# A graph-attention and mixture-of-experts kernel: fewer waits on TensorE, router terms on one weight load, the expert bias as one float32r product of 24 rows

## The edit

It does three things.

Waits: in TensorE's order, waits on semaphores are left out or stand only for the first batch or group. Tiles wait at k = 0 and k = 12 of 16 for fewer semaphores, where they waited for two at k = 0, 4, 8 and 12.

Router: the high and low halves of the router weights lie side by side (`rwb`, 16 columns). A block's 6 products of 8 columns become 2 of 16 columns (x high) and 2 of 8 (x low); VectorE adds the two halves of the result.

Bias: `combine` is written three times side by side (24 columns). After the turn ScalarE copies the 24 rows twice, once plain and once as float32r with a sign, and VectorE combines them into rows high, low, high. b2 is laid out once as high, high, low. The bias is then one float32r product of 24 rows for each block.

```diff
-        b2_sb = sb("b2_sb", [NE, D])
-        rwh, rwl = (sb(n, [P, KC, NE], F32R) for n in ("rwh", "rwl"))
+        b2_sb = sb("b2_sb", [3 * NE, D], F32R)
+        rwb = sb("rwb", [P, KC, 2 * NE], F32R)
+        rwh, rwl = rwb[:, :, 0:NE], rwb[:, :, NE:2 * NE]
...
+            cT = lambda g: xTl[0:3 * NE, (g + 1) % 2, 0, :]
...
 # VectorE
-                        v.tensor_copy(lg[0:Q, 0:n, :], ob1[0:Q, 0:n * NE].rearrange("p (b e) -> p b e", e=NE)).then_inc(S["lgc"], 1)
+                        v.tensor_reduce(lg[0:Q, 0:n, :], ob1[0:Q, 0:2 * n * NE].rearrange("p (b t e) -> p b e t", t=2, e=NE), AX, ALU.add).then_inc(S["lgc"], 1)
...
-                        v.tensor_tensor(o1, o1, o2, ALU.add).then_inc(S["cm"], 1)
+                        v.tensor_tensor(cmb[0:Q, u, 0:n, :].rearrange("p b (t e) -> p b t e", e=NE), o1.unsqueeze(2).to_broadcast(thrice),
+                                        o2.unsqueeze(2).to_broadcast(thrice), ALU.add).then_inc(S["cm"], 1)
...
+                    def split_weights(g):
+                        w = size(g) * Q
+                        dve.wait_ge(S["cc"], 2 * (g + 1))
+                        if g > 0:
+                            dve.wait_ge(S["yb"], TC(g - 1, len(parts(g - 1)) - 1))
+                        v.scalar_tensor_tensor(cT(g)[:, 0:w], cF[:, 0:w], inner[:, 0:1], cT(g)[:, 0:w], ALU.mult, ALU.subtract).then_inc(S["cs"], 1)
...
                             experts(p, s0 + k)
+                            if s0 + k == 2:
+                                split_weights(p)
...
 # TensorE: d_of_edges
-                            pe.wait_ge(fld[b % RING], fetched(b))
-                            pe.wait_ge(S["otc"], b + 1)
                             if b > 0:
-                                pe.wait_ge(S["arg"], b)
-                                pe.wait_ge(S["msg"], QUADS * b)
                                 pe.wait_ge(S["oh"], QUADS * b - 1)
+                            else:
+                                pe.wait_ge(S["otc"], 1)
 # chain
                         elif k == 5:
-                            pe.wait_ge(S["x1m"], b + 1)
                             pe.wait_ge(S["oh"], QUADS * b + 1)
...
                         elif k == 9:
-                            pe.wait_ge(S["rho"], b + 1)
                             pe.wait_ge(S["oh"], QUADS * b + 2)
 # aggregate
-                        if k % 4 == 0:
-                            pe.wait_ge(S["msg"], QUADS * b + q + 1)
-                            pe.wait_ge(S["oh"], QUADS * b + q + 1)
-                        if k == 0 and b > 0:
-                            pe.wait_ge(S["rs"], b)
+                        if k == 0:
+                            if b > 0:
+                                pe.wait_ge(S["rs"], b)
+                            else:
+                                pe.wait_ge(S["oh"], QUADS - 1)
+                        elif k == 12:
+                            pe.wait_ge(S["oh"], QUADS * b + QUADS)
 # output(g, e, 1)
                             if e == 0:
-                                pe.wait_ge(S["cc"], g + 1)
-                            else:
+                                pe.wait_ge(S["cc"], 2 * (g + 1))
+                            elif last < 2:
                                 pe.wait_ge(S["ya"], YC(g, e - 1, 1))
 # prepare, here s == 29; s == 11, 13, 17 and 35 likewise lose one wait or two
-                            pe.wait_ge(S["xk"], NC_(g))
                             if part == 0:
-                                after_output(now, 4)
-                                pe.wait_ge(S["x1"], TC(g, len(parts(g)) - 1))
+                                if g > 0:
+                                    after_output(now, 4)
+                                else:
+                                    pe.wait_ge(S["xk"], NC_(g))
 # router, s == 35
-                                t = exact(ob1[0:Q, i * NE:(i + 1) * NE], [(xTh[:, u, k, cols], xTl[:, u, k, cols]) for k in range(KC)],
-                                          [(rwh[:, k, :], rwl[:, k, :]) for k in range(KC)])
+                                for k in range(KC):
+                                    T.matmul(ob1[0:Q, 2 * i * NE:2 * (i + 1) * NE], xTh[:, u, k, cols], rwb[:, k, :], start=k == 0, stop=False)
+                                for k in range(KC):
+                                    t = T.matmul(ob1[0:Q, 2 * i * NE:(2 * i + 1) * NE], xTl[:, u, k, cols], rwb[:, k, 0:NE], start=False, stop=k == KC - 1)
 # weights
-                        after_output(g - 1, 7 - behind(g) // 6)
-                        pe.wait_ge(S["lgc"], g + 1)
                         pe.wait_ge(S["cm"], g + 1)
                         for i in range(size(g)):
-                            t = T.transpose(ob1[0:NE, i * Q:(i + 1) * Q], cmb[0:Q, g % 2, i, :], ident[0:Q, 0:Q])
+                            t = T.transpose(ob1[0:3 * NE, i * Q:(i + 1) * Q], cmb[0:Q, g % 2, i, :], ident[0:Q, 0:Q])
 # bias
-                        pe.wait_ge(S["cc"], g + 1)
+                        pe.wait_ge(S["cs"], g + 1)
                         pe.wait_ge(S["ya"], YC(g, 0, 1))
...
-                            t = T.matmul(ob1[0:Q, j * D:(j + 1) * D], cT[:, i * Q:(i + 1) * Q], b2_sb[:, :], start=True, stop=True)
+                            t = T.matmul(ob1[0:Q, j * D:(j + 1) * D], cT(g)[:, i * Q:(i + 1) * Q], b2_sb[:, :], start=True, stop=True)
 # ScalarE: weights
-                        A.copy(cT[:, 0:size(g) * Q], ob1[0:NE, 0:size(g) * Q]).then_inc(S["cc"], 1)
+                        A.copy(cF[:, 0:w], ob1[0:3 * NE, 0:w]).then_inc(S["cc"], 1)
+                        A.activation(cT(g)[:, 0:w], ob1[0:3 * NE, 0:w], ACT.Copy, scale=sign[:, 0:1]).then_inc(S["cc"], 1)
```

More of the change, by code:

```diff
@@ L616, in gnn_ffn_kernel @@
             oT = s2("oT", [P, 2, KC, Q])
-            cT = oT[0:NE, :, :, :].rearrange("p b k c -> p (b k c)")[:, 0:GB * Q]
+            b2raw, b2low = xn[0:3 * NE, 0, :], xn[0:3 * NE, 1, :]
+            cF = oT[0:3 * NE, :, :, :].rearrange("p b k c -> p (b k c)")[:, 0:GB * Q]
+            inner, sign = (s2(n, [3 * NE, 1]) for n in ("inner", "sign"))
+            last3, keep2 = (s2(n, [3 * NE, 1]) for n in ("last3", "keep2"))
             EVEN = GB * Q + GB * Q % 2
@@ L620, in gnn_ffn_kernel @@
             xTl = s2("xTl", [P, 2, KC, EVEN], F32R)
+            b2high = xTh[0:3 * NE, 0, 0, 0:D]
+            cT = lambda g: xTl[0:3 * NE, (g + 1) % 2, 0, :]
             hT = s2("hT", [P, 2, KC, GB * Q])
@@ L636, in gnn_ffn_kernel @@
             wt = s2("wt", [P, GB, 2])
-            cmb = s2("cmb", [P, 2, GB, NE])
-            cmb2 = s2("cmb2", [P, GB, NE])
+            cmb = s2("cmb", [P, 2, GB, 3 * NE])
+            cmb1, cmb2 = (s2(n, [P, GB, NE]) for n in ("cmb1", "cmb2"))
             S = {n: sem(n) for n in (
                 "lk init am zr otc D e eT x1m X CC CBp rho rT arg wm sc al oh msg rs agg ev "
-                "w1c w1l on tt oc pj x1 va sq xk tu uh ul rt lgc dif exr cm ct cc yb yd yi h1 gl y2 ya st tops").split()}
+                "w1c w1l on tt oc pj x1 va sq xk tu uh ul rt lgc dif exr cm ct cc cs b2 yb yd yi h1 gl y2 ya st tops").split()}
             W1AT = 33
@@ L645, in gnn_ffn_kernel @@
             assert (NB - 1 - W1AT) * ROW >= NE * KC * D
-            ld_w1, ld_ffn = sem("ld_w1"), sem("ld_ffn")
+            ld_w1, ld_ffn, ld_b2 = sem("ld_w1"), sem("ld_ffn"), sem("ld_b2")
             fld = [sem(f"fld{r}") for r in range(RING)]
@@ L715, in _ @@
                             sp.dma_start(wout_sb[:, :, :], W_out.rearrange("(k p) n -> p k n", p=P)).then_inc(ld_ffn, 16)
-                            sp.dma_start(b2_sb[:, :], b2).then_inc(ld_ffn, 16)
+                            for j in range(3):
+                                sp.dma_start(xn[j * NE:(j + 1) * NE, 0, :], b2).then_inc(ld_b2, 16)
                             with nc.allow_non_contiguous_dma(reason="biases by partition"):
@@ L960, in combine @@
                             dve.wait_ge(S["ct"], g - 1)
-                        o1, o2 = cmb[0:Q, u, 0:n, :], cmb2[0:Q, 0:n, :]
+                        o1, o2 = cmb1[0:Q, 0:n, :], cmb2[0:Q, 0:n, :]
                         ids = iotaR[0:Q, 0:NE].unsqueeze(1).to_broadcast([Q, n, NE])
@@ L966, in combine @@
                               v.tensor_tensor(o2, o2, wt[0:Q, 0:n, 1:2].to_broadcast([Q, n, NE]), ALU.mult))
-                        v.tensor_tensor(o1, o1, o2, ALU.add).then_inc(S["cm"], 1)
+                        thrice = [Q, n, 3, NE]
+                        v.tensor_tensor(cmb[0:Q, u, 0:n, :].rearrange("p b (t e) -> p b t e", e=NE), o1.unsqueeze(2).to_broadcast(thrice),
+                                        o2.unsqueeze(2).to_broadcast(thrice), ALU.add).then_inc(S["cm"], 1)
                     def begin_y(g):
@@ L1037, in low_w1, with split_b2 @@
                         v.tensor_tensor(w1l[:, e, :, :], w1raw[:, e, :, :], w1h[:, e, :, :], ALU.subtract).then_inc(S["w1l"], 1)
+                    def split_b2():
+                        dve.wait_ge(ld_b2, 16 * 3)
```

(59 more changed lines are left out.)

## The program it belongs to

```python
# N=6250 nodes, D=256, E=100000 edges sorted by dst, H=4 heads of 64, 8 experts, top 2
h = einsum('ni,hid->nhd', layernorm(x), W)
e = leaky(h[src]@a_src + h[dst]@a_dst)                 # per edge and head
alpha = exp(min(e - segment_max(e, dst)[dst], 20.0))
msg = alpha / (segment_sum(alpha, dst)[dst] + 1e-8) * h[src]
x = x + segment_sum(msg, dst).reshape(N, 256) @ W_out
t = layernorm(x)
logits = t @ router_w.T                                # [N, 8]
rw, re = top_k(softmax(logits), 2);  rw = rw / max(sum(rw), 1e-12)
combine = zeros(N, 8) with rw at re
x = x + t + sum over e of combine[:, e:e+1] * (gelu(t @ w1[e] + b1[e]) @ w2[e] + b2[e])
```

## The kernel as it stood

| | before |
|---|---|
| time, median of 3 runs | 1543.26 us (1542.12 to 1544.17) |
| span of the profiled execution | 1540.1 us |
| time of the profiled execution itself | not listed apart; the runs took 1542.12 to 1544.17 us |
| PE busy (x instructions) | 1407.5 us, 91% (7327) |
| PEld busy | 1141.6 us, 74% |
| DVE busy | 1098.5 us, 71% |
| ACT busy | 980.3 us, 64% |
| POOL busy | 835.1 us, 54% |
| PE's share of the chain that ended last | 74%, "issue" 6% |

### Profiler output for the unedited kernel

How to read it: one execution, slowest core, us unless ns; L and a number is a source line. 1 busy time by engine, 2 the same in 40 slices (tenths; PEclk the granted TensorE clock), 3 DMA queues, 4 the chain that set the end, 5 groups by cost and what they waited for, 6 DMA issues and landing times.

```text
span 1540.1 us, 29587 instructions
## 1 busy us (share of the span) xinstructions
PE 1407.5 (91%) x7327; PEld 1141.6 (74%) x7327; DVE 1098.5 (71%) x3031; ACT 980.3 (64%) x2505; POOL 835.1 (54%) x886
## 2 busy tenths in 40 slices
PE   5925775999999999999999999999999999999998
PEld 4813454788888888888888887878787878787887
DVE  6726765677777777777777787877777777777543
ACT  3714554576767676766667676767676767676732
POOL 1347777665666666565656565656565656561000
PEclk9966867799999999999999999999999999999999
DMA  9564654434343434343434343434434343473000
GB/s 221 145 193 121 193 146 118 128 99 124 107 126 105 125 104 125 104 120 111 117 112 118 114 117 113 117 111 115 114 106 124 102 129 99 133 90 59 1 17 18
DMA packets 89788, 174.83 MB, mean 114 GB/s; under 512 B 22455, under 2 KB 56049, under 8 KB 89593
## 3 DMA queue, kind: packets, MB, share of 16 engines
q0 software_dynamic: 40448, 111.89, 28.1%
q1 hardware_dynamic: 48071, 60.77, 13.2%
q10 hardware_dynamic: 1106, 0.27, 0.1%
HBM read 159.24 MB, written 14.43 MB: 113 GB/s over the span
## 4 chain that ended last, share of the span: by engine, by line
PE 74%; issue 6%; DVE 5%; POOL 4%; ACT 4%; ACTq 1%; DMA 1%; DVEq 0%; POOLq 0%
PE agg_ps L1117 24%; PE ob L1192 20%; PE hb L1146 15%; POOL ring L740 4%; PE kbank L1079 3%; PE ob L1223 2%; PE ob L1146 2%; PE ob L1258 2%; PE ob L1198 1%; ACT acc L1336 1%; DVE ring L848 1%; PE kbank L1095 1%; ACT agg_ps L1339 1%; PE kbank L1094 1%; DVE oh L785 1%
## 5 line engine op out<-in xcount | busy, mean ns | idle before, releaser
L740 POOL DMA_INDIRECT ring<-table,srcE x832 | 803.0, 965 | 504.3 <-PE agg_ps L1117 264.8
L1117 PE MATMUL agg_ps<-ring,oh 128*128 128x260 f32 x1664 | 550.9, 424 | 19.8 <-ACT agg_ps L1339 10.3
L1336 ACT COPY acc<-agg_ps x831 | 307.7, 370 | 188.1 <-PE agg_ps L1117 120.4
L1192 PE MATMUL ob<-w_sb,hT 128*125 128x256 f32 x1600 | 408.4, 380 | 1.6
L1339 ACT COPY agg_ps<-zc 128x260 f32 x832 | 314.6, 378 | 98.6 <-ACT acc L1336 3.2
L1117 PEld LDWEIGHTS agg_ps<-ring,oh 128*128 128x128 f32 x1664 | 292.2, 199 | 86.7 <-issue 55.2
L1192 PEld LDWEIGHTS ob<-w_sb,hT 128*125 128x125 f32 x1600 | 295.8, 188 | 52.7 <-issue 9.6
L848 DVE TENSOR_TENSOR ring<-ring,kbank 128x1024 f32<-128x1024 f32 x208 | 244.7, 1213 | 50.3 <-ACT ring L1358 50.1
L1368 ACT ACTIVATE hT<-hb,b_sb 128x375 f32<-128x375 f32 (+1 forms) x272 | 154.0, 566 | 146.0 <-PE hb L1146 145.1
L983 DVE SCALAR_TENSOR_TENSOR y<-ob,cmb,y 125x256 f32<-125x256 f32 x400 | 188.9, 475 | 46.7 <-PE ob L1192 43.1
L1146 PE MATMUL hb<-xTh,w1l 128*128 128x376 f32 (+1 forms) x544 | 186.3, 423 | 0.0
(11 more groups left out here) (271 smaller groups left out, 1376.8 us busy)
## 6 DMA issues: line engine op xcount, KB each, us to landing
OT<-relb_d SPq DMA_DIRECT2D x52, 512.0 KB
ring<-table,srcE POOLq DMA_INDIRECT x832
y<-in_x_dram SPq DMA_DIRECT2D x50, 125.0 KB
out_dram<-y SPq DMA_DIRECT2D x50, 125.0 KB
table<-hrow SPq DMA_DIRECT2D x25, 227.5 KB
acc<-in_x_dram SPq DMA_DIRECT2D x2, 1568.0 KB
acc<-in_L_ffn_w_dram SPq DMA_DIRECT2D x1, 2048.0 KB, 14.3
w_sb<-in_L_ffn_w_dram SPq DMA_DIRECT2D x1, 2048.0 KB
```

The source lines that it names most:

```text
L740: pool.indirect_dma_start(out=rings[b % RING][:, k, :], out_offset=None, in_=table[:, :], in_offset=bass.IndirectOffsetOnAxis(ap=srcE[:, t ...
L1117: T.matmul(aggf[:, bass.ds(bank_of[k // 8][k % 8], ROW)], oh[:, (4 * b + q) % OHQ, k % 4, :], rings[b % RING][:, k, :], start=False, stop= ...
L1192: t = T.matmul(o[0:Q, 0:D], hT[:, e % 2, f, cols], w2_sb[:, e, f, :], start=f == 0, stop=f == KC - 1)
L1336: A.copy(accf[:, bass.ds(row_of[h][k % 8], ROW)], aggf[:, bass.ds(closed[h][k % 8], ROW)]).then_inc(S["ev"], 1)
```

## A guess before measuring

The prediction took TensorE to bound the main stage. From 1543 us it took 18 (router), 18 (bias) and 23 (waits) and added 10 back, giving 1494 us, range 1468 to 1520.

## Measured

Run time went down by 1.7%.

| | before | changed |
|---|---|---|
| median | 1542.69 us | 1516.64 us |
| lowest to highest | 1542.07 to 1544.17 us | 1514.91 to 1517.90 us |
| ratio to before | | 0.9832, 95% interval 0.9818 to 0.9846 |
| span profiled | 1540.1 us | 1513.6 us |
| PE busy (x instructions) | 1407.5 us (7327) | 1381.5 us (7177) |

The change saves 26.1 us, 1.7%. This lies inside the stated range, but the forecast gain was 49 us. PE's busy time fell by 26.0 us, about what the time fell. The gain lies in the main stage: from the first turn of the `combine` weights on TensorE to the last it is 1213.5 us before (296.9 to 1510.4 us from the span's start) and 1188.3 us in the changed kernel (296.0 to 1484.3), 25.2 us less.

A forecast was written before the change was run, and what follows sets the result against it.

The forecast's parts named there:

- 18 us for the router: Router products in each group: 18 become 12, each paced by its weight load of 189 ns, saving 18 us in all.
- 18 for the bias's slots: Bias products on TensorE: single float32r passes cut 1.22 and 0.62 us to 0.4 and 0.2, saving 18 us.
- 23 for the waits: Waits in TensorE's order, seen as gaps marked "issue": dropping them regains 16 + 7 = 23 us; the least certain term.
- The 10 us taken back: Loss set against the savings: 5 us for added ScalarE and VectorE work, 5 for other waits the faster TensorE meets.
- 5 us for the second ScalarE copy and the added VectorE work: Copy ahead of the first group output on the second bank, VectorE's 375-column pass: most hides, 5 us lost.
- The 0.3 us a batch: Waits dropped from TensorE's per-batch work: 0.3 us regained in each of 52 batches, 16 us.
- The 7 us for the groups' waits: Waits dropped from the groups' work, such as before the transposes: 0.4 us regained a group, 7 us.

## Review

### Why the prediction had the direction right and the gain twice too large

The kernel became 26.1 us faster, 1542.7 to 1516.6 us. The main cause is that TensorE, busy for 197 of 200 us in the main stage before and after, has less to do there: six router products fewer in each group of three blocks, bias products in one float32r pass in place of a float32 product of two records, and fewer waits that stand before its products. Applied alone, the router's part gave 12.1 us, the bias 9.2 us (16 us of shorter slots, less 6.8 us of new waits) and the waits 8.5 us. That TensorE bounds this stage and that what leaves it comes off the time was right; PE's busy time fell by 26.0 us.

The forecast had 18 us for the router, 18 for the bias's slots and 23 for the waits, less 10 for added work and new waits, 49 in all. The step that failed most is the term for the waits, 14.5 us too large; the router's was 5.9 us too large and the bias's 2. The 10 us taken back were 3.2 too many. This makes 19.2 of the 22.9 us that are missing; the other 3.7 us are the difference between the parts alone and together. That the time still lay in the range of 1468 to 1520 us, 3.4 us from its slow end, is owed to the width of the range.

**The router, 18 us forecast, 12.1 measured.** The step priced a product by the length of its weight load record, 0.19 us. The products follow each other faster than that. The timeline of PE in the kernel before shows what a product takes, from one start to the next:

```profile
897.88 0.36 PE L1146 MATMUL ob<-rwh,xTl 128*125 128x8 f32 x2
898.10 0.36 PE L1146 MATMUL ob<-rwl,xTh 128*125 128x8 f32 x2
```

Two products take 0.22 us, one 0.11 us. Six fewer in each of 17 groups are 6 x 0.11 x 17 = 11 us. In the changed kernel a product of 16 columns is no slower than one of 8:

```profile
884.34 0.36 PE L1282 MATMUL ob<-rwb,xTl 128*125 128x8 f32 x2
884.56 0.36 PE L1280 MATMUL ob<-rwb,xTh 128*125 128x16 f32 x2
884.78 0.36 PE L1282 MATMUL ob<-rwb,xTl 128*125 128x8 f32 x2
```

So the number of columns does not set the pace. What both have alike is the load of 125 columns of weights; that it sets the pace, at 0.11 us and not at the record's 0.19, is argued and not shown. The Trainium skill, page "TensorE: Matmul & The Clock Gate", section "LDWEIGHTS (loading the stationary operand)", gives a load as the number of columns over 1.2, in ns; for 125 columns that would be 104 ns as an estimate. The pace in this trace, 0.11 us, agrees.

**The bias, 18 us forecast for its slots, 16 measured, 9.2 left.** The slots on TensorE shrank by 1.22 - 0.59 = 0.63 us and 0.62 - 0.30 = 0.32 us a group, 16 us over 17 groups. That it came close has some luck in it: with slots of 0.4 and 0.2 us, as forecast, the difference is 1.24 us a group, and the forecast wrote 1.1. Against this stood 5 us for the second ScalarE copy and the added VectorE work, most of which was said to hide; here 6.8 us came back. Between the turn of the weights and the next tiles, ScalarE also has to clear the bank of each tile. In one group of the changed kernel (timeline, PE and ScalarE) this ends too late:

```profile
454.06 0.38 ACT L1377 COPY acc<-agg_ps  x1 [2.32 <-issue]
454.55 0.38 ACT L1380 COPY agg_ps<-zc 128x260 f32 x1
...
455.06 0.70 PE L1148 MATMUL agg_ps<-ring,oh 128*128 128x260 f32 x2 [0.32 <-ACT agg_ps L1380]
```

From 350 to 1400 us these waits rose from 4.0 to 10.8 us with the bias alone, 6.8 us, and 16 - 6.8 is the 9.2 us that the bias brought; with an interval of 2 us to either side, the close agreement is luck. That ScalarE's copies cost waits was shown by their count: with a third copy, to a place that nobody reads, the wait was 16.8 us, with two 10.9, and with one, VectorE reading PSUM in place of it, 5.8 (repeated: 10.4 with two, 7.0 with one). With one copy left the wait is still 1.8 to 3.0 us above the 4.0 of the kernel before. The shorter bias products, behind which TensorE asks for the next bank sooner, are a likely reason; it was not tested. ScalarE is busy for only 65% of the span. Its share of busy time did not tell that at this place it has no slack. It stands idle for 2.32 us, marked "issue", ahead of the copy before that clearing, where its order has loads of registers, and in the kernel before for 1.80 us at the same place; that these loads turn 0.56 us of copy into a late bank is argued from the order and was not tested.

**The waits, 23 us forecast, 8.5 measured.** The 0.3 us a batch was nearly twice too large: with the per-batch waits dropped alone the kernel was 8.7 us faster, 0.17 us for each of 52 batches. The 7 us for the groups' waits was nothing: with those dropped alone the ratio was 0.9999, with 0.9991 to 1.0008. The forecast took a gap before the transposes, 0.97 us from tile to transposes, for the cost of wait instructions, as it was marked "issue". It was a wait for VectorE's accumulation, and that wait stays in the changed kernel, where the distance is 0.93 us: the ten gaps sum to 3.6 us before and to 3.3 us with the groups' waits dropped, now with VectorE as releaser. What the per-batch waits cost shows on the side of the weight loads: PEld's "issue" idle ahead of the tiles fell by 9.8 us when they went, and by nothing when the groups' waits went. That a wait costs time where it holds back such a load fits this; no run tested it apart.

**The 10 us taken back.** Its direction was right. One part, waits for ScalarE's cleared banks, was 6.8 us. Whether router and bias also take from each other (21.3 us as a sum, 17.6 together) is within their intervals.

**A version that beats both.** With ScalarE's plain copy gone, VectorE reading the turned weights from PSUM and its pass one step earlier, the kernel took 1510.45 us where the changed one, run beside it, took 1515.96 us, and 1513.08 us at another time, a ratio to the kernel before of 0.9798 (0.9783 to 0.9813) and 0.9811 (0.9797 to 0.9824).

### What to carry to other kernels

Price a short product by the distance between starts, not by the length of its record or of its load. Before counting on a removed wait, ask which of several waits at one place came last: here the others, before the transposes, were worth nothing, and "issue" hid the one that counted. When work moves to an engine that is 65% busy, look at what that engine does next for the bounding engine: here one ScalarE copy of 0.5 us a group more came with 3.4 to 5.9 us more of idle TensorE over some 14 groups.

### What the runs showed of the hardware that was not expected

The granted TensorE clock fell in stretches in which TensorE was never idle. With every router product made twice, 36 products of 8 columns in a row, the pace went from 0.11 to 0.21 us a product after about 2.5 us, and the two stretches of ten microseconds around it had granted clocks of 0.81 and 0.85. With a tile's product and six hidden products of 376 columns between the two sets of 18, some groups kept 1.00 and others fell to 0.84 with the same order of work. The 18 products in a row of the kernel before, and the 12 of the changed one, did not lower it: both kernels read 1.00 from 300 to 1480 us. But it can fall behind 18 in a row. With the waits alone dropped from the kernel before, the clock fell behind them in one group (timeline of PE, then the busy times with the granted clock):

```profile
1371.55 0.36 PE L1144 MATMUL ob<-rwh,xTh 128*125 128x8 f32 x2
1371.77 1.16 PE L1115 MATMUL agg_ps<-ring,oh 128*128 128x260 f32 x2
...
1360.00:1370.00 10.00, 10.00 (x55) 8.22 (x54) 7.82 (x27) 7.19 (x18) 5.89 (x7) 1.00 0.94 136
1370.00:1380.00 10.00, 10.00 (x52) 9.21 (x51) 7.58 (x21) 6.75 (x17) 5.09 (x6) 0.83 0.94 79
```

That group took 79.8 us where it takes 78.9 in the kernel before. With the per-batch waits alone dropped the same stands at 1214 us (0.83 from 1210 to 1220). So the gain of a part can hide a microsecond of lost clock. Two profiled executions of the version with one copy both have such a fall (0.83 from 1280 to 1290), two of the changed kernel have none after 300 us. The Trainium skill, page "TensorE: Matmul & The Clock Gate", section "Part 1: The HAM clock gate (the "warmup" mystery)", names 1.2 and 2.4 GHz as the two states and says that the gate follows how busy TensorE has been; the halved pace agrees with the two states, and these rows add a fall with TensorE busy throughout.

So one run can be read wrongly from its sum alone: the router's products made twice cost 57.3 us, which is 0.19 us for each of 300 extra products, the very figure of the forecast. At full clock they cost 0.10 to 0.12 us each; the rest was the clock.
